# A graph network on one core: layer 0's input in four pieces and layer 1's first columns and rows made within layer 0

## What was changed

The input features are made in four pieces (`QUARTERS`). The first 2048 columns of adjacency blocks 0 and 1 are loaded ahead of the halves of `x`. The features of the first three pieces are now made on ScalarE, with the shift as bias, and those of the last on VectorE. TensorE waits in block 0 for the piece that a chunk needs, and the low parts of pieces 2 and 3 are made within block 0. The second half of the features has a tile of its own and no longer uses a row tile. The set-up of layer 1's weights stands in block 5. In every block ScalarE normalises the block before at chunk 5 (it was 4), TensorE transposes it after chunk 6 (it was 5), and the copy of the transposed features and the stores come a slot later; the load of the next adjacency rows is split around the stores. The first four `right` groups and the first two `left` groups are made in blocks 17 to 22, into columns of banks 0 and 1, and their key columns are copied by VectorE in blocks 18 to 22. At the start of layer 1 the store of block 24 follows the loads of the two first feature pieces, and the high part of the first adjacency tile is made ahead of the first logits.

```diff
...
+QUARTERS = [(0, 8), (8, 13), (13, 20), (20, 26)]
...
-        h_0 = [tile.rearrange("p (b d) -> p b d", d=D) for tile in (s_right[:], row[1])]
-        a_left, a_right, scratch = side[0][:], side[1][:], new_x[0][:]
+        h_later = sb("h_later", [P, NP])
+        scratch = sb("scratch", [P, D])[:]
+        norm_shift = sb("norm_shift", [P, NB])
+        h_0 = [tile[:].rearrange("p (b d) -> p b d", d=D) for tile in (s_right, h_later)]
+        a_left, a_right = side[0][:], side[1][:]
...
         def right_bank(g):
 
-            return ps[:, (2, 3, 7, 6)[g] if g < 4 else 7, 0:4 * GB[g]].rearrange("p (b c) -> p b c", c=4)
+            at = MAXW + 16 * (g // 2) if g < 4 else 0
+            return ps[:, g % 2 if g < 4 else 7, at:at + 4 * GB[g]].rearrange("p (b c) -> p b c", c=4)
...
                     final = isinstance(half, int) and half == NB // 2 - 1
 
-                    wait_past(sp, s["h_out"], b - 1)
-                    sp.dma_start(base[k][:], at(base_from, b)).then_inc(s["base_in"][k], 16)
-                    if final and k == 1 and n == 0:
-
+                    if not final:
+                        load_adj_2(half + 1, k, 0)
+                    if b >= 2:
+                        store(half - 1, k)
+                    if b == 14:
                         stored_until(PIECES[2])
                         load_ht_piece(0)
                         load_ht_piece(1)
+                    sp.dma_start(base[k][:], at(base_from, b)).then_inc(s["base_in"][k], 16)
+                    if not final:
+                        load_adj_2(half + 1, k, 1)
+                    if final and k == 1 and n == 0:
+
                         stored_until(PIECES[3])
                         load_ht_piece(2)
-                    if not final:
-                        load_adj_2(half + 1, k)
-                    if isinstance(half, int) and b == 0:
-                        return
-                    store(*previous(half, k))
...
                 sp.wait_ge(s["multiplied"], steps * NB)
                 load_h_piece(0)
                 load_h_piece(1)
+                store(NB // 2 - 1, 0)
...
 
             for i in range(2):
+                load_adj(phases[0], 0, 0, i)
                 of_i = slice(i * HALF_NB, (i + 1) * HALF_NB)
                 sp.dma_start(h_0[i], x[of_i].rearrange("b p d -> p b d")).then_inc(phases[0]["x_in"][i], 16)
             for i in range(2):
-                load_adj(phases[0], 0, i)
+                load_adj(phases[0], 0, 1, i)
...
                 pe.wait_ge(s["lo_done"], value + 1)
+                if value < NCH:
+                    last_block = min(NB, (c + 1) * (CW // P)) - 1
+                    pe.wait_ge(s["prep_lo"], next(b1 for b0, b1 in QUARTERS if last_block < b1))
...
-            pe.wait_ge(s["prep_lo"], NB + s["block0"])
...
+            SIDES_AT = {17: [(right, 0)], 18: [(right, 1)], 19: [(left, 0)], 20: [(right, 2)], 21: [(right, 3)],
+                        22: [(left, 1)]}
...
+                if b == 17:
+                    pe.wait_ge(first["wts_set"], 1)
+                    pe.wait_ge(first["m_out"], 1)
...
+                    if c == 4 and b in SIDES_AT:
+                        for side_of, g in SIDES_AT[b]:
+                            side_of(g)
+                    if c == 6 and b > 0:
+                        turn_h(s, *previous(half, k))
...
-            for i in range(2):
-
-                of_i = slice(i * HALF_NB, (i + 1) * HALF_NB)
+            def first_features(i):
+
+                b0, b1 = QUARTERS[i]
                 act.wait_ge(s["prep_h"], i + 1)
-                act.activation(values[:, of_i, 0, :], h_0[i], ACT.Relu).then_inc(s["prep_hi"], HALF_NB)
+                for b in range(b0, b1):
+                    tile = h_0[b // HALF_NB][:, b % HALF_NB, :]
+                    last = act.activation(tile, tile, ACT.Relu, bias=norm_shift[:, b:b + 1], scale=norm[:, b, 3:4])
+                last.then_inc(s["prep_hi"], 1)
+
+            def first_values(i):
+                b0, b1 = QUARTERS[i]
+                if i < 3:
+                    act.wait_ge(s["prep_hi"], 2 * i + 1)
+                else:
+                    act.wait_ge(s["prep_h"], 4)
+                act.activation(values[:, b0:b1, 0, :], first_h(i), ACT.Relu).then_inc(s["prep_hi"], 1)
...
-            act.wait_ge(s["prep_lo"], NB)
...
-                    if not (isinstance(half, int) and b == 0):
-                        if c == 4:
-                            normalised_0(s, *previous(half, k))
-                        if c == 6:
-                            ht_copy(s, *previous(half, k))
-
+                    if b > 0 and c == 5:
+                        normalised_0(s, *previous(half, k))
+                    if b > 1 and c == 0:
+                        ht_copy(s, half - 1, k)
+
+            for i in range(2):
+                first_features(i)
+                first_values(i)
             for c in range(AHEAD):
                 hi_part(s, stream(0, 0, c, ring=3), c)
+            first_features(2)
+            first_values(2)
+            first_values(3)
...
-            act.wait_ge(phases[0]["turned"], NCH * NB)
-            act.wait_ge(phases[0]["multiplied"], NCH * NB)
-            left_copy(0)
-            left_copy(1)
-            normalised_0(phases[0], *end)
-            value_hi_1(0)
-            ht_copy(phases[0], *end)
 
             def leaky_logit(t):
 
@@ -1386,6 +1401,16 @@
                 wait_past(act, first["stored"], 16 * STORES_1 * g)
                 act.activation(hto_1[:, k], misc_bank(g, k)[:, 0:D].rearrange("p (c n) -> p c n", n=P), ACT.Copy)\
                    .then_inc(first["h_out"], 1)
+
+            ht_copy(phases[0], *previous(*end))
+            act.wait_ge(phases[0]["turned"], NCH * NB)
+            act.wait_ge(phases[0]["multiplied"], NCH * NB)
+            left_copy(0)
+            normalised_0(phases[0], *end)
+            left_copy(1)
+            ht_copy(phases[0], *end)
+            adj_hi_part(0)
+            value_hi_1(0)
...
-                if 0 <= p + 1 < PAIRS:
+                if 1 <= p + 1 < PAIRS:
                     adj_hi_part(p + 1)
...
-            link = chained(s["prep_chain"], 0)
-            for i in range(2):
-
-                dve.wait_ge(s["x_in"][i], 16)
-                for j in range(HALF_NB):
-                    b = i * HALF_NB + j
-                    last = dve.bn_stats(norm_parts[:, b, :], h_0[i][:, j, :])
-                link(last)
-                for j in range(HALF_NB):
-                    b = i * HALF_NB + j
+            prep_link = chained(s["prep_chain"], 0)
+
+            def first_moments(i):
+                b0, b1 = QUARTERS[i]
+                dve.wait_ge(s["x_in"][b0 // HALF_NB], 16)
+                for b in range(b0, b1):
+                    last = dve.bn_stats(norm_parts[:, b, :], h_0[b // HALF_NB][:, b % HALF_NB, :])
+                prep_link(last)
+                for b in range(b0, b1):
                     last = dve.bn_aggr(norm[:, b, 0:2], norm_parts[:, b, :])
-                link(last)
-                of_i = slice(i * HALF_NB, (i + 1) * HALF_NB)
-                dve.tensor_scalar(norm[:, of_i, 2], norm[:, of_i, 1], LN_EPS, None, ALU.add).then_inc(s["prep_var"], 1)
-            for i in range(2):
-
+                prep_link(last)
+                dve.tensor_scalar(norm[:, b0:b1, 2], norm[:, b0:b1, 1], LN_EPS, None, ALU.add)\
+                   .then_inc(s["prep_var"], 1)
+
+            def first_shift(i):
+                b0, b1 = QUARTERS[i]
                 dve.wait_ge(s["prep_rstd"], i + 1)
-                for j in range(HALF_NB):
-                    b = i * HALF_NB + j
-                    last = dve.tensor_scalar(h_0[i][:, j, :], h_0[i][:, j, :], norm[:, b, 0:1], norm[:, b, 3:4],
-                                             ALU.subtract, ALU.mult)
+                dve.scalar_tensor_tensor(out=norm_shift[:, b0:b1], in0=norm[:, b0:b1, 0], scalar=-1.0,
+                                         in1=norm[:, b0:b1, 3], op0=ALU.mult, op1=ALU.mult).then_inc(s["prep_h"], 1)
+
+            def last_features():
+
+                dve.wait_ge(s["prep_rstd"], 4)
+                for b in range(*QUARTERS[3]):
+                    tile = h_0[1][:, b - HALF_NB, :]
+                    last = dve.tensor_scalar(tile, tile, norm[:, b, 0:1], norm[:, b, 3:4], ALU.subtract, ALU.mult)
                 last.then_inc(s["prep_h"], 1)
...
+            def first_values_lo(i):
+                b0, b1 = QUARTERS[i]
+                dve.wait_ge(s["prep_hi"], 2 * (i + 1) if i < 3 else 7)
+                dve.scalar_tensor_tensor(out=values[:, b0:b1, 1, :], in0=first_h(i), scalar=0.0,
+                                         in1=values[:, b0:b1, 0, :].bitcast(F32), op0=ALU.max, op1=ALU.subtract)\
+                   .then_inc(s["prep_lo"], b1 - b0)
+
+            def set_weights():
+
+                dve.wait_ge(first["wts_in"], 9 * 16)
...
+            RIGHT_COPIED_AT = {18: 0, 19: 1, 21: 2, 22: 3}
...
```

(120 more changed lines are left out.)

## The computation

```python
h = relu(layernorm(x))
# layer 0
mask = adj > 0
head = mask / max(sqrt(sum(mask)), eps)          # by row
inc = adj + head
x = x + (inc @ h) / sum(inc)
h = relu(layernorm(x))
# layer 1
hs = h @ W_sa
s_left = hs @ a[:D]                              # by query
s_right = hs @ a[D:]                             # by key
e = where(adj != 0, exp(-leaky_relu(s_left[:, None] + s_right[None, :])), 0)
x_a = (e / sum(e)) @ hs
x_b = adj @ (h @ W_gcnb) + b
x = x + sigmoid(attn_a * x_a + attn_b * x_b)     # attn_*: gates from adj @ h and h
# layers 2 and 3: dense attention with adj as a bias or a factor
```

## Where the time went without the edit

| | before |
|---|---|
| time, median of three | 2717.91 us |
| time of the profiled execution | 2719.59 us |
| its span in the profile | 2717.8 us |
| TensorE matmul busy | 2583.7 us (95%) |
| VectorE busy | 1913.2 us (70%) |
| ScalarE busy | 1536.6 us (57%) |
| GpSimd busy | 2020.4 us (74%) |
| mean granted clock of TensorE | 0.995 |

### One profiled run, no edit

One profiled execution on the slowest core, in us unless ns is written; L12 is line 12 of the kernel. 1 busy time (PEld: TensorE's weight loads), 2 busy tenths in 40 slices (PEclk: granted clock), 3 DMA queues, 4 the chain that ended last, 5 costly groups with the idle time before them and its releaser, 6 DMA issues. The chain is left out here.

```text
span 2717.8 us, 44264 instructions
## 1 busy us (share of the span) xinstructions
PE 2583.7 (95%) x15604; PEld 2491.8 (92%) x15604; DVE 1913.2 (70%) x3513; ACT 1536.6 (57%) x2760; POOL 2020.4 (74%) x1315
## 2 busy tenths in 40 slices
PE   3999998999999999999999999999999899999997
PEld 3888888999999978999999889999999889999997
DVE  7677775777777767777776756666667566666676
ACT  4677765666666543444444565555556655555554
POOL 4666655788878746887778968777778777777787
PEclk9999998999999999999999999999999999999999
DMA  5444435233333335233333332333334623333333
GB/s 175 142 165 165 158 131 180 96 105 105 116 112 119 124 112 182 94 111 111 108 129 100 111 131 97 105 105 105 105 103 135 197 78 107 111 115 105 103 106 109
DMA packets 198221, 330.77 MB, mean 122 GB/s; under 512 B 14448, under 2 KB 137840, under 8 KB 194672
## 3 DMA queue, kind: packets, MB, share of 16 engines
q1 hardware_dynamic: 194096, 324.01, 36.8%
q10 hardware_dynamic: 3904, 3.93, 0.4%
HBM read 286.47 MB, written 41.42 MB: 121 GB/s over the span
## 5 line engine op out<-in xcount | busy, mean ns | idle before, releaser
L2262 POOL TENSOR_TENSOR wts_lo<-ring,wts_hi 128x768 fp32r<-128x768 f32 (+1 forms) x351 | 632.1, 1801 | 281.8 <-ACT wts_hi L1523 281.0
L2270 POOL TENSOR_TENSOR ring<-ring,top_m 128x768 f32<-128x768 f32 (+1 forms) x321 | 586.6, 1828 | 50.0 <-ACT top_m L1510 50.0
L1110 PE MATMUL ps<-wts_hi,values 128*128 128x384 f32 (+1 forms) x1404 | 487.8, 347 | 25.9 <-POOL wts_lo L2262 22.8
L1523 ACT ACTIVATE wts_hi<-ring 128x768 fp32r<-128x768 f32 (+1 forms) x351 | 288.0, 821 | 384.1 <-PE ps L1114 372.9
L1071 PE MATMUL ps<-q_hi,keys 128*128 128x384 f32 (+1 forms) x1404 | 478.7, 341 | 10.6 <-DVE ring L1995 4.3
L1112 PE MATMUL ps<-wts_lo,values 128*128 128x384 f32 (+1 forms) x1404 | 468.1, 333 | 0.0
L1114 PE MATMUL ps<-wts_hi,values 128*128 128x384 f32 (+1 forms) x1404 | 467.8, 333 | 0.0
L1072 PE MATMUL ps<-q_lo,keys 128*128 128x384 f32 (+1 forms) x1404 | 467.2, 333 | 0.0
L1073 PE MATMUL ps<-q_hi,keys 128*128 128x384 f32 (+1 forms) x1404 | 466.9, 333 | 0.0
L2020 DVE TENSOR_TENSOR ps<-ps,ring 128x384 f32<-128x384 f32 (+1 forms) x648 | 354.9, 548 | 57.8 <-ACT ring L1485 23.6
L1485 ACT ACTIVATE ring<-ps 128x384 f32<-128x384 f32 (+1 forms) x450 | 214.9, 479 | 190.9 <-PE ps L1073 190.7
(11 more groups left out here) (192 smaller groups left out, 5775.7 us busy)
## 6 DMA issues: line engine op xcount, KB each, us to landing
adj_ring<-in_adj_t SPq DMA_DIRECT2D x312, 384.0 KB, 3.0
adj<-in_adj_t SPq DMA_DIRECT2D x104, 384.0 KB, 3.0
row_in<-in_adj SPq DMA_DIRECT2D x26, 1024.0 KB, 5.3
row_in<-in_adj SPq DMA_DIRECT2D x26, 640.0 KB, 3.9
adj_ring<-in_adj_t_end SPq DMA_DIRECT2D x39, 256.0 KB, 3.1
ht_g<-ht_mid SPq DMA_DIRECT2D x23, 384.0 KB, 4.5
ht_mid<-hto_g SPq DMA_DIRECT2D x16, 384.0 KB, 4.6
keys<-ht_mid SPq DMA_DIRECT2D x32, 192.0 KB, 4.0
```

What stands on the lines that cost most here:

```text
L1110: pe.matmul(bank, values[:, jb, 0, of_d], hi[:, u, 0:wide], start=(jb == 0), stop=False, skip_group_check=True)
L1523: act.activation(wts_hi[:, t % 2, :, 0:GW[t // STEPS]], slot_of(t), ACT.Copy).then_inc(s["hi_done"], 1)
L2262: nc.gpsimd.tensor_tensor(wts_lo[:, t % 2, :, 0:wide], slot_of(t), wts_hi[:, t % 2, :, 0:wide].bitcast(F32), ALU.subtract)\
L2270: nc.gpsimd.tensor_tensor(slot_of(t), slot_of(t), top_m[:, None, 0:GW[g]].broadcast_to((P, 2, GW[g])), ALU.subtract).then_inc(s["subbed"], 1)
```

## A guess before measuring

The prediction took TensorE, at 95% of the span, to bound the kernel. Its terms, 6.5 + 2 - 1.5 + 7.5, about 14.5 us less, gave 2703 us, with a range of 2693 to 2711 us.

## Measured

New time over old: 0.9922, so faster.

The changed kernel takes 2697.30 us (median of 4 runs, 2696.62 to 2697.52) and the kernel before 2718.36 us (4 runs, 2716.69 to 2719.89): 21.1 us less. The ratio is 0.9922, with an interval of 0.9905 to 0.9939. The span of the profiled execution fell from 2717.8 to 2695.6 us, 22.2 us.

What follows compares the result with a forecast made beforehand.

Steps and rivals of the forecast that it cites:

- The start: Before and in block 0: first multiplication at 38 to 40 us, not 47.10; net gain 6 to 7 us.
- The blocks: TensorE's waits for the incidence in layer 0's blocks: normalisation and turn a chunk later gain 2 us in all.
- The groups in the blocks: Six key and query groups, 1.3 us each, largely fill TensorE's wait before the next incidence; about 1.5 us of loss.
- The step to layer 1: From 412.83 to 430.71 us: feature loads start at once, first logit about 3 us earlier; gain 7 to 8 us.
- The way to the other side: Late pieces delay counts and masks of blocks 0 and 1, moved work stretches blocks 17 to 22; 13 us, 2725 us.

## Afterwards

### Why the prediction was right about the way and too small

The forecast was 2703 us, with a range of 2693 to 2711 us; measured were 2697.3 us, 21.1 us less than before where 14.5 us were forecast. The main cause is the start together with the later turn of the features. With the whole start put back as it was the kernel took 2707.0 us, so the start is worth 9.7 us; with the turn alone put back it took 2704.2 us, so the turn is worth 6.9 us, of which 5.9 us stand in the traces at the end of layer 0. With layer 1's first groups back behind the last block it took 2700.0 us (2.7 us), with ScalarE's old order at the step to layer 1 2698.3 us (1.0 us, no more than the noise). The four make 20.3 of the 21.1 us; as each was put back alone, the sum is no proof that nothing else counts.

**The start: right mechanism, term too small.** The prediction put the first multiplication at 38 to 40 us and the net gain at 6 to 7 us. It came at 33.8 us, and the net gain is 9.7 us. What was mis-sized is how early the counts are out of the way: the prediction had ScalarE's counts stand ahead of its features as a cost. The first mask ran at 7.0 us, while x was still being loaded, and the features began at 17.75 us, straight behind the counts (17.64 us) and just as their first shift was ready (17.72 us), so the counts cost them nothing. What is given back was about right: 2.0 us in block 0, where 1 to 2 were forecast. The 1.6 us by which the weight set-up lengthened block 5 had been left out. Putting only the order of loads back moved the first mask, transpose and multiplication alike by 8.84 us (2707.4 us); the new order of loads with the engines' old orders gave 2709.4 us. So the gain is neither of the loads nor of the queues, but of both: rows that land first are of use where masks and counts stand first in the queues. (Ahead of x stand block 0's rows alone; block 1's come behind it.) The Trainium skill says in "TensorE: Matmul & The Clock Gate", section "Architectural detail: the array is 16× 32×32, not 1× 128×128", that the queues of ScalarE and VectorE are strictly first in, first out. By that rule rows that land early can't help an engine whose queue has other work first. The trace agrees: with the new loads under the old orders the first chunk's mask was ready at 27.7 us, yet ScalarE stood for 2.53 us waiting for the features and took its first count only behind them, at 37.94 us. With x landing 2.5 us later the first multiplication moved from 47.2 to 50.1 us.

**The blocks: here the step failed.** The prediction said that moving the normalisation and the turn by a chunk doesn't shorten ScalarE's counts, and gave it 2 us. The counts aren't shorter, but they end sooner. A block's period is a loop: counts of the next row, scale, incidence, transposes of its first and second chunk on TensorE, ScalarE again with high parts and counts. What the prediction left out is that TensorE's turn of the features stood in this loop, 0.22 us just ahead of the second chunk's transposes; ScalarE waited 0.59 us for them. With the later turn the way from the incidence to that chunk's high part fell from 4.34 to 4.12 us, and every period from 14.03 to 13.80 us: 5.9 us over layer 0, and 6.9 us at the end by the medians. A small piece of work within a loop that bounds is multiplied by the number of turns, here over 20.

**The groups in the blocks: right that they fit, wrong that they cost.** The forecast was 1.5 us of loss. The period from block 19 to block 20 was 13.79 us with the groups there and 13.80 us without them: they lie wholly in TensorE's wait for the next row.

**The step to layer 1: size right.** Forecast were 7 to 8 us; from the last block's sum to the end the two traces differ by 7.2 us. That it is inside the forecast is in part luck. By the spans behind the last sum the moved groups, which themselves took 8.0 us, are 2.9 us of it, the turn of the features 1.7 us (though these arose far behind the step), and ScalarE's order nothing; 2.6 us remain that no run tried apart. The first logit started 3.3 us sooner after the last sum, as forecast (3 us). For the rest the loads of layer 1's features are one candidate: they were issued 1.9 us behind the start of the last sum before and are issued 0.2 us ahead of it now. That the first product comes 9.9 us sooner after the last sum yields only this much for two reasons that the traces show: the first attention product comes only 7.1 us sooner (14.4 us behind the last sum, 21.5 us before), and the clock goes with it. TensorE stood, the granted clock fell to 0.50, which is 1.2 GHz, and stayed there until 417.5 us.

**The way to the other side** was late pieces that delay the counts and moved work that stretches the blocks. Beyond the 2.0 us in block 0 only the set-up in block 5 did so, by 1.6 us. Its time of 2725 us isn't the sum of its terms: 13 us more than the forecast are 2716 us, and 13 us more than the time before 2731 us.

### What to carry to other kernels

Where several engines prepare the first tile, order the loads and the queues by the same chain, and try the two together: here one of them alone showed nothing, and the other a loss. In a steady loop follow the chain that closes it through every engine, even through ones busy for little more than half of the time, and shift what stands in it without being part of it by a slot. An idle time tells where to look; the gain is the length of the piece that leaves the loop. Small work on the bottleneck engine was free in a slot where it waits anyway; but taking the same work away from a stretch that another chain bounds gives back only what that chain allows: 2.7 of 8.0 us here.

### What the runs showed of the hardware

Starting work early on a TensorE that has stood gained next to nothing here. Granted clock in the stretches after the step, in the kernel with the early first product (busy us of each engine with instructions, then PEclk, DMA share, GB/s):

```profile
405.00:410.00 5.00, 4.18 (x12) 3.70 (x12) 1.84 (x3) 3.86 (x7) 0.00 (x0) 0.50 1.08 381
410.00:415.00 5.00, 2.43 (x8) 2.43 (x9) 3.99 (x4) 4.76 (x8) 3.71 (x3) 0.50 0.58 190
415.00:420.00 5.00, 5.00 (x23) 5.00 (x22) 4.88 (x6) 2.70 (x5) 5.00 (x3) 0.73 0.88 302
```

and in the kernel with ScalarE's old order at the step to layer 1, whose first product came 5.9 us later:

```profile
405.00:410.00 5.00, 0.00 (x0) 0.00 (x0) 1.70 (x2) 4.36 (x7) 0.23 (x1) 0.50 1.08 379
410.00:415.00 5.00, 3.32 (x10) 3.35 (x11) 3.58 (x6) 4.61 (x8) 5.00 (x3) 0.50 0.58 190
415.00:420.00 5.00, 5.00 (x29) 5.00 (x29) 2.40 (x4) 2.09 (x4) 4.76 (x4) 0.98 0.88 307
```

In the first about 27 products ran at 1.2 GHz, in the second 11; a product at the lower level is followed 0.32 us later by the next, at the upper one 0.18 us. So 16 more slow products cost some 2.2 us; with the wait of 2.60 us for the attention split this is 4.8 of the 5.3 us by which the lead of 5.9 us shrinks up to the 28th product. The Trainium skill says in "TensorE: Matmul & The Clock Gate", section "What's actually happening", that the lower clock is the state after idleness and that activity releases it. The trace agrees: 0.50 after TensorE had stood, and 1.00 again under unbroken work.

The release came at very different points from kernel to kernel: after 3.3 us of work in the kernel with the later first product, and 11.7 us after the first product, with a pause of 2.6 us between, in the changed one. Four other kernels have the changed kernel's order at this step. With only the old order of the first loads the clock rose 3.0 us after the first product (415.37 to 418.38 us), fell again in the wait for the attention split and was low from 422.22 to 425.2 us. With only the old turn of the features it rose after 3.7 us and was low again from 418.84 to 422.0 us. With the old start the first 30 products ran at the lower level, with the new loads alone the first 20. In these four the 37th product starts 19.9, 20.1, 21.0 and 19.4 us behind the last sum; in the changed kernel it does so 21.0 us behind it, and with the later first product 21.4 us. So the early first product was worth 0.4 us in the changed kernel's trace, and by the other traces it would be worth up to 2.0 us. Whether a kernel has the same course in each of its runs isn't shown, as each has one trace.
